# The opening of a fused attention kernel: scale moved into the row maximum, first weights in four pieces, statistics reordered

## The edit

The scale leaves the weights and biases and becomes the constant of the row maximum of attention A (-SCALE_A in place of -1). All POOL scalings of `raw` and of the query bias go, those of the seven later groups too. The first weight tile is loaded as four transfers and split in four pieces, which become steps of their own: piece 0 ahead of the first transposes, piece 1 before the first projections, pieces 2 and 3 behind them. The statistics of batches 1 to 3, and their reciprocal deviation, move behind the first projections. The output bias and the identity get semaphores of their own, and the mask is loaded later.

```diff
@@ plan() @@
     do("stats", 0)
     do("rstd", 0, 4)
     do("a_norm", 0)
-    for b in range(1, BATCH):
-        do("stats", b)
-    do("rstd", 4, NT)
+    do("a_w0", 0)
     for f in range(KT):
         do("a_turn", 0, f)
-    do("a_w0")
+    do("a_w0", 1)
     for which in range(2):
         do("a_proj", 0, which)
         after(1, "a_proj_lo", 0, which)
+    do("a_w0", 2)
+    do("stats", 1)
     flush()
+    do("a_w0", 3)
+    for b in range(2, BATCH):
+        do("stats", b)
+    do("rstd", 4, NT)
...
@@ transfers @@
             load_x(0)
-            e.dma_start(ident_f[:, :], ident).then_inc(dma_const, 16)
+            e.dma_start(ident_f[:, :], ident).then_inc(dma_ident, 16)
+            for part in range(4):
+                cols = slice(512 * part, 512 * part + 512)
+                e.dma_start(raw[:, cols], wa[0][:, cols]).then_inc(dma_w0[part], 16)
+            e.dma_start(bias[:, :, :], ba).then_inc(dma_bias, 16)
             e.dma_start(mask[:, SEQ - P:SEQ], mask_tri).then_inc(dma_const, 16)
-            e.dma_start(raw[:, 0:GWORDS], wa[0]).then_inc(dma_w[0], 16)
-            e.dma_start(bias[:, :, :], ba).then_inc(dma_bias, 16)
...
@@ TensorE, a_proj; a_v waits for piece 2, a_out for piece 3 @@
-                    q.wait_ge(*w_split.after(g, 3))
+                    q.wait_ge(*w_split.after(g, 3 if g else which))
...
@@ ScalarE @@
                 elif step == "a_w0":
-                    q.wait_ge(dma_w[0], 16)
-                    q.wait_ge(*scaled.after())
-                    copy(W_hi[:, 0, :], raw[:, 0:GWORDS]).then_inc(w_first_high.next(), 1)
-                    q.wait_ge(dma_bias, 32)
+                    (part,) = k
+                    cols = slice(512 * part, 512 * part + 512)
+                    q.wait_ge(dma_w0[part], 16)
+                    copy(W_hi[:, 0, cols], raw[:, cols]).then_inc(w_first_high.next(part), 1)
+                    if part == 1:
+                        q.wait_ge(dma_bias, 16)
...
@@ VectorE @@
                 elif step == "a_w0":
-                    q.wait_ge(dma_const, 32)
-                    q.wait_ge(*w_first_high.after())
-                    remainder(W_lo[:, 0, :], raw[:, 0:GWORDS], W_hi[:, 0, :]).then_inc(w_split.next(0, 3), 1)
-                    q.wait_ge(dma_bias, 32)
-                    q.wait_ge(*scaled.after())
+                    (part,) = k
+                    cols = slice(512 * part, 512 * part + 512)
+                    q.wait_ge(*w_first_high.after(part))
+                    remainder(W_lo[:, 0, cols], raw[:, cols], W_hi[:, 0, cols]).then_inc(w_split.next(0, part), 1)
+                    if part == 1:
+                        q.wait_ge(dma_const, 16)
+                        q.wait_ge(dma_bias, 16)
+                        q.wait_ge(*mask_zero.after())
...
-                    e.tensor_tensor_reduce(s_ap, s_ap, mask[:, SEQ - cols:SEQ], -1.0, 3.0e38, ALU.add, ALU.min,
+                    e.tensor_tensor_reduce(s_ap, s_ap, mask[:, SEQ - cols:SEQ], (-SCALE_A, -1.0)[w], 3.0e38, ALU.add, ALU.min,
...
@@ GpSimd @@
-            e.memset(mask[:, 0:SEQ - P], 0.0)
-            e.wait_ge(dma_bias, 32)
-            e.wait_ge(dma_w[0], 16)
-            e.tensor_scalar(bias[:, 0, :], bias[:, 0, :], SCALE_A, None, ALU.mult)
-            e.tensor_scalar(raw[:, 0:512], raw[:, 0:512], SCALE_A, None, ALU.mult).then_inc(scaled.next(), 1)
+            e.memset(mask[:, 0:SEQ - P], 0.0).then_inc(mask_zero.next(), 1)
...
                 elif step == "a_wsplit":
-                    if part == 0:
-                        e.tensor_scalar(raw[:, cols], raw[:, cols], SCALE_A, None, ALU.mult).then_inc(
-                            w_scaled.next(g, part), 1)
-                        q.wait_ge(*w_scaled.after(g, part))
```

More of the change, by code:

```diff
@@ L433, in hybrid_program @@
         dma_x = [sem(f"x_loaded{b}") for b in range(BATCH)]
-        dma_const = sem("masks_loaded")
+        dma_const = sem("mask_loaded")
+        dma_ident = sem("identity_loaded")
         dma_small = sem("mix_tables_loaded")
@@ L437, in hybrid_program @@
         dma_w = [sem(f"wa_loaded{g}") for g in range(NG)]
+        dma_w0 = [sem(f"wa_first_loaded{part}") for part in range(4)]
         dma_bias = sem("biases_loaded")
+        dma_bo = sem("bo_loaded")
         dma_bw = sem("b_weights_loaded")
@@ L448, in hybrid_program @@
             tally(n) for n in ("stats_summed", "stats_aggregated", "eps_added", "std_rooted", "rstd_inverted"))
[L449 to L452, removed]
+        xn_made, xn_turned, xt_high, xt_low = (
+            tally(n) for n in ("xn_made", "xn_turned", "xt_high", "xt_low"))
+        w_first_high, w_high, w_split, o_biased = (
+            tally(n) for n in ("wa_first_high", "wa_high", "wa_split", "x_biased"))
         first_norm = tally("b_first_normed")
+        mask_zero = tally("mask_zero")
+        mask_zero.expect()
         projected, qk_high, qk_low, v_made, v_high, v_low = (
@@ L528, in hybrid_program @@
             elif step == "a_w0":
-                scaled.expect()
-                w_first_high.expect()
-                w_split.expect(0, 3)
+                w_first_high.expect(*k)
+                w_split.expect(0, *k)
             elif step == "a_bias":
@@ L534, in hybrid_program @@
             elif step == "a_wsplit":
-                if k[1] == 0:
-                    w_scaled.expect(*k)
                 w_high.expect(*k)
@@ L766, in _ @@
             load_x(0)
-            e.dma_start(ident_f[:, :], ident).then_inc(dma_const, 16)
+            e.dma_start(ident_f[:, :], ident).then_inc(dma_ident, 16)
[3 more added lines that the diff above has]
+            e.dma_start(bias[:, :, :], ba).then_inc(dma_bias, 16)
             e.dma_start(mask[:, SEQ - P:SEQ], mask_tri).then_inc(dma_const, 16)
-            e.dma_start(raw[:, 0:GWORDS], wa[0]).then_inc(dma_w[0], 16)
-            e.dma_start(bias[:, :, :], ba).then_inc(dma_bias, 16)
             for b in range(1, BATCH):
                 load_x(b)
-            e.dma_start(bo_bc[:, :], bo.to_broadcast([P, DM])).then_inc(dma_bias, 16)
+            e.dma_start(bo_bc[:, :], bo.to_broadcast([P, DM])).then_inc(dma_bo, 16)
             for dst, src in ((wv_t_sb, wv_t), (router_sb, router), (conv_sb, conv_w)):
@@ L777, in _ @@
             for step, *k in STEPS:
-                if step == "a_w0":
+                if step == "a_w0" and k[0] == 3:
                     q.wait_ge(*w_split.after(0, 3))
@@ L848, in columns @@
                 return last
-            e.wait_ge(dma_const, 32)
+            e.wait_ge(dma_ident, 16)
             for step, *k in STEPS:
@@ L872, in _ @@
                     s = g % 2
-                    q.wait_ge(*w_split.after(g, 3))
+                    q.wait_ge(*w_split.after(g, 3 if g else 2))
                     q.wait_ge(*xt_low.after(b, 1))
@@ L909, in _ @@
                     s = (u // BATCH) % 2
+                    q.wait_ge(*w_split.after(u // BATCH, 3))
                     kb = free_bank(step, u, half)
@@ L1713, in _ @@
                     q.wait_ge(*xt_low.after(b, 1))
+                    q.wait_ge(dma_bo, 16)
                     e.tensor_tensor(tiles, tiles, bo_bc[:, :].unsqueeze(1).to_broadcast([P, 4, DM]),
```

## The computation

```python
def _L0_attn_a_ref(x, W_Q, W_K, W_V, W_O, b_Q, b_K, b_V, b_O):
    ATTN_SCALE = np.sqrt(D_HEAD).astype(np.float32)
    q = jnp.einsum('bpd,hde->bphe', x, W_Q) + b_Q
    k = jnp.einsum('bpd,hde->bphe', x, W_K) + b_K
    v = jnp.einsum('bpd,hde->bphe', x, W_V) + b_V
    scores = jnp.einsum('bqhe,bkhe->bhqk', q, k) / ATTN_SCALE
    causal = jnp.tril(jnp.ones((S, S), bool))
    scores = jnp.where(causal, scores, IGNORE)
    attn = jax.nn.softmax(scores, axis=-1)
    z = jnp.einsum('bkhe,bhqk->bqhe', v, attn)
    return jnp.einsum('bqhe,hed->bqd', z, W_O) + b_O

x = x + _L0_attn_a_ref(_layernorm(x), ...)
x = x + _L0_ffn_ref(_layernorm(x), ...)
x = x + _L0_attn_b_ref(_layernorm(x), ...)
x = x + _L0_ffn_ref(_layernorm(x), ...)
```

## Where the time went without the edit

| what | value |
|---|---|
| median time of 3 runs | 1414.08 us (1413.75 to 1414.71) |
| profiled execution, its own time | 1413.31 us |
| span of the profiled execution | 1411.5 us |
| PE busy | 1257.3 us (89%) |
| DVE busy | 1025.5 us (73%) |
| ACT busy | 851.0 us (60%) |
| POOL busy | 684.4 us (48%) |
| chain that ended last | PE 61%, DVE 21%, ACT 11%, POOL 3%, issue 3%, DMA 1% |

### Profiler output for the unedited kernel

How to read it: one execution, slowest core, us unless ns; L and a number is a source line. 1 busy time by engine, 2 the same in 40 slices (tenths; PEclk the granted TensorE clock), 3 DMA queues, 4 the chain that set the end, 5 groups by cost and what they waited for, 6 DMA issues and landing times.

```text
span 1411.5 us, 23470 instructions
## 1 busy us (share of the span) xinstructions
PE 1257.3 (89%) x8128; PEld 1090.0 (77%) x8128; DVE 1025.5 (73%) x2881; ACT 851.0 (60%) x2224; POOL 684.4 (48%) x713
## 2 busy tenths in 40 slices
PE   3899999999999999999966946999989989997784
PEld 2789999999999999999856835677677767775784
DVE  5776666666666666667737976788878868885596
ACT  2656665666666566666554524778768767775661
POOL 1734435253442624423438653556556556774453
PEclk9999999999999999999988978999999999999896
DMA  4000000000000000100021120000000000000001
GB/s 136 1 31 1 31 1 31 1 1 31 1 31 1 1 31 1 31 1 1 1 68 38 38 89 1 1 1 1 1 2 1 1 1 1 1 1 1 1 15 46
DMA packets 16198, 23.88 MB, mean 17 GB/s; under 512 B 5840, under 2 KB 13392, under 8 KB 15056
## 3 DMA queue, kind: packets, MB, share of 16 engines
q1 hardware_dynamic: 16080, 22.37, 5.1%
HBM read 20.27 MB, written 2.10 MB: 16 GB/s over the span
## 4 chain that ended last, share of the span: by engine, by line
PE 61%; DVE 21%; ACT 11%; POOL 3%; issue 3%; DMA 1%; POOLq 0%; SPq 0%; DVEq 0%; ACTq 0%
PE bank L827 16%; PE bank L829 16%; PE bank L828 16%; PE bank L838 6%; PE bank L1065 4%; ACT b_probs L1132 3%; DVE bank L1405 2%; DVE m_oo L1568 2%; DVE b_qr L1660 2%; DVE stats L1331 1%; DVE b_Ul L1343 1%; ACT b_Qh L1088 1%; DVE b_Ql L1343 1%; ACT b_PT L1088 1%; DVE OP_lo L1343 1%
## 5 line engine op out<-in xcount | busy, mean ns | idle before, releaser
L1741 POOL TENSOR_TENSOR a_probs<-a_probs,a_rinv 128x128 f32<-128x128 f32 (+3 forms) x256 | 184.2, 720 | 393.1 <-DVE a_rinv L1412 393.1
L1405 DVE CUSTOM_DVE_ANT_0 bank<-bank,mask 128x128 f32<-128x128 f32 (+3 forms) x512 | 249.3, 488 | 9.7 <-PE bank L829 7.9
L1132 ACT ACTIVATE a_probs<-bank,a_negmax 128x128 f32<-128x128 f32 (+3 forms) x256 | 135.2, 528 | 171.0 <-DVE a_negmax L1405 171.0
L1741 POOL TENSOR_TENSOR b_probs<-b_probs,b_rinv 128x256 f32<-128x256 f32 (+2 forms) x192 | 166.2, 872 | 132.8 <-DVE b_rinv L1412 126.3
L1132 ACT ACTIVATE b_probs<-bank,b_negmax 128x128 f32<-128x128 f32 (+3 forms) x256 | 134.7, 526 | 69.1 <-DVE b_negmax L1405 68.4
L838 PE MATMUL bank<-ident_f,b_probs 128*128 128x128 f32 x640 | 118.3, 283 | 19.9 <-ACT b_PT L1088 18.5
L1343 DVE TENSOR_TENSOR a_PTl<-bank,a_PTh 128x128 fp32r<-128x128 f32 (+3 forms) x256 | 124.3, 486 | 8.9 <-ACT a_PTh L1088 0.3
L1088 ACT ACTIVATE a_PTh<-bank 128x128 fp32r<-128x128 f32 (+3 forms) x256 | 110.2, 431 | 31.4 <-PE bank L838 31.2
L1088 ACT ACTIVATE b_PT<-bank 128x128 f32<-128x128 f32 (+3 forms) x256 | 110.6, 433 | 12.0 <-PE bank L838 11.9
L838 PE MATMUL bank<-ident_f,a_probs 128*128 128x128 f32 x640 | 112.8, 275 | 5.6 <-DVE a_PTl L1343 5.6
L827 PE MATMUL bank<-OP_hi,a_W_hi 128*128 128x512 f32 x256 | 105.4, 412 | 13.7 <-DVE a_W_lo L1343 12.6
(11 more groups left out here) (187 smaller groups left out, 4187.5 us busy)
## 6 DMA issues: line engine op xcount, KB each, us to landing
raw<-wa SPq DMA_DIRECT2D x8, 1024.0 KB, 4.8
X<-x SPq DMA_DIRECT2D x4, 512.0 KB, 8.4
b_wo<-wout_b SPq DMA_DIRECT2D x4, 512.0 KB, 4.2
out<-X SPq DMA_DIRECT2D x16, 128.0 KB, 1.8
b_qbt<-wqb_t SPq DMA_DIRECT2D x8, 128.0 KB, 2.5
b_wqraw<-wqb_pe SPq DMA_DIRECT2D x8, 128.0 KB, 4.1
raw<-wmix SPq DMA_DIRECT2D x2, 384.0 KB, 4.3
b_tabs<-rope_tab SPq DMA_DIRECT2D x1, 768.0 KB, 4.3
```

The costliest lines, as they stand in the source:

```text
L1132: e.activation(probs[:, n % 2, i, 0:cols], bank[kb][:, 0:cols], ACT.Exp, bias=negmax[:, n % 8, i:i + 1], scale=-1.0, accum_out=rowsum[:, n ...
L1405: e.tensor_tensor_reduce(s_ap, s_ap, mask[:, SEQ - cols:SEQ], -1.0, 3.0e38, ALU.add, ALU.min, (a_negmax, b_negmax)[w][:, n % 8, i:i + 1]). ...
L1741: e.tensor_tensor(pr, pr, (a_rinv, b_rinv)[w][:, n % 8, i:i + 1].to_broadcast([P, cols]), ALU.mult).then_inc(normed[w].next(n, i), 1)
```

## Measured

The kernel needs nearly the same time, 0.21% less.

| | before | after |
|---|---|---|
| median of 19 runs each | 1413.57 us (1412.25 to 1415.77) | 1410.49 us (1409.07 to 1413.52) |
| ratio after to before | | 0.9979, 95% interval 0.9972 to 0.9986 |
| span of the profiled execution | 1411.5 us | 1408.7 us |
| POOL busy | 684.4 us | 672.5 us |
| DVE busy | 1025.5 us | 1023.5 us |

The account below looks back on a forecast made before the run. VectorE's queue was taken to bound the opening, TensorE the kernel from about 96 us. The opening's 3.0 to 3.6 us, taken as 3.6, plus nothing from the vanished scalings, gave 1410.4 us, range 1407.8 to 1413.2.

Parts of the forecast that it names:

- The chain to the first maxima: Opening: projection near 12, VectorE resumes near 18.1, first row maximum 27.1 instead of 30.16, second 30.8 instead of 34.40.
- The cost of a weight piece: Opening, VectorE: each weight remainder takes a quarter of 3.59 us, two of them 1.8 us.
- The lead is passed on until TensorE fills up: After the first maxima: VectorE and ScalarE pass the opening's lead to each other, so 3.6 us was taken.
- The vanished scalings give nothing: Later weight groups: dropping seven GpSimd scalings gives nothing, because they lie beside a full TensorE.
- The slower way that was named: Fill: TensorE idles some 5 us, then half clock; 3.6 us won become some 3 lost, near 1417; slower 0.05.
- the main term: Opening: earlier projection and row maxima bring 3.0 to 3.6 us, taken as 3.6, reaching the end nearly whole.

## Review

### Why the prediction was right, and which steps were off

The forecast was 1410.4 us, faster by 3.6; measured were 1410.49 and 3.08 us. That the time was hit to 0.1 us is in part luck: the forecast started from 1414.08 us for the kernel before, the median of three runs, and 19 runs gave 1413.57. The main cause of the gain is the place of the later statistics. Behind the first projection instead of ahead of it they let the projection start at 12.04 instead of 23.25 us, and they hide TensorE's slow stretch that follows. With the statistics alone put back ahead of the transposes the kernel took 1417.15 us, slower than before, and its lead in attention A, once TensorE is full (how much earlier than in the kernel before a unit starts, read at 126 us), went from +2.87 to -3.00 us.

- **The chain to the first maxima was right.** Forecast: projection near 12, VectorE held up until ScalarE's copy of the third weight piece at 18.1, first row maximum of the scores 27.1, second 30.8. Measured: 12.04, 18.53, 27.02, 30.44.
- **The cost of a weight piece was mis-sized, harmlessly.** A quarter of the old 3.59 us, 0.9 us, was put in; a piece takes 0.69. The 3.59 us were not the instruction's length: with GpSimd's addition moved away from it in the kernel before, the same remainder took 2.29 us.
- **"The lead is passed on until TensorE fills up" failed.** 3.96 us of lead ahead of VectorE's normalisation of batch 2, at 44 us in the changed kernel, became 2.87. Its four instructions take 1.38 us beside an idle GpSimd and took 3.50 us here, beside GpSimd's weight split; in the kernel before they took 2.53.
- **"The vanished scalings give nothing" failed for one of the seven.** Later groups indeed lie beside a full TensorE, and from 100 us on the lead does not change, but the scaling of the second group stood at 42 us, where VectorE sets the pace. With GpSimd's 1.49 us per group put back as a multiplication by 1 the kernel took 1408.73 us instead of 1410.49 and its lead grew from 2.87 to 5.50: the normalisation fell to 2.40 us, TensorE's pause behind it from 4.06 to 2.96, and the granted clock between 48 and 56 us stayed at 1.00 where it had been 0.84 and 0.73. The scale change alone, on the kernel before, made it slower (1416.17 us, ratio 1.0018), and 1.0 us of its loss stands at the same normalisation.
- **The slower way that was named is real, and was avoided by the order.** The forecast feared that TensorE, idle for some 5 us between the keys and the first scores, would then run at half its clock through the fill. TensorE paused 5.14 us and ran at granted clocks of 0.50 and 0.64 from 20 to 28 us. It cost little because VectorE had the statistics to do meanwhile. With the statistics put back early, a pause of 3.44 us and a clock of 0.50 fell on the path, and a lead of 1.5 us at the first maximum was -0.8 at the second.
- **Two of the four weight pieces stood in a bad place.** VectorE waited 6.04 us for a copy that stands behind the keys in ScalarE's queue. With all four pieces ahead of the projection that wait is gone and the first maximum came 2.0 us earlier (25.07 against 27.02), though the projection starts 2.4 us later. The kernel took 1409.07 us, which is not clear of 1410.49 by the intervals. With the wait filled by two pieces and two batches of statistics it took 1406.01 us.

So the forecast met the time because the main term was right and two errors partly met: the chain was worth 4.0 us, not 3.6, and about 1.1 of it was lost again, which left 2.87.

The Trainium skill, page "SBUF — State Buffer", section "Who interferes with whom", says that VectorE and GpSimd share one pair of ports to SBUF, that an instruction of the one which needs it holds it to its end and the other waits in full, and that a VectorE instruction with two SBUF inputs meets only GpSimd instructions that read SBUF. The traces agree: in the kernel with the wait filled and GpSimd's weight split moved, a remainder with two SBUF inputs that began 0.28 us behind a GpSimd addition of 2.38 us (14.86 and 14.58) took 2.65 us, close to the 2.10 us until the addition's end plus the 0.66 us that it takes alone.

What is left open: the lead in the two mixers and in attention B moves by 1 to 2 us from execution to execution, in stretches where the granted clock is below 1.00 (0.87 and 0.84 from 690 to 900 us, before and after). And three executions, one of the unchanged kernel among them, ran 0.02 us per unit slower from 126 us on than the others. No run here tells why.

### What to carry to other kernels

When a stage is brought forward, follow the engine that has to do its leftovers, and put into its idle time work that has no need to wait: filling VectorE's 6 us of waiting with two batches of statistics and two weight pieces took the lead in attention A from 2.87 to 7.49 us and the kernel from 1410.49 to 1406.01 us. Removing work from an engine off the path moves its later work, and what that collides with has to be read at the new place: setting GpSimd's weight split apart from VectorE's normalisation as well brought 1402.82 us, and moving its first addition away from VectorE's remainder too 1402.40 us, 0.88% under the kernel before. Long instructions that look expensive may be waiting; compare the same shape elsewhere in the trace before splitting them.

### What the runs showed of the hardware that was not expected

- An instruction's duration in the profile includes waiting for the other engine: the 128x2048 remainder is listed with 3.59 us beside a GpSimd addition and with 2.29 us without, and no idle time is shown ahead of it.
- The order of two starts 0.3 to 0.4 us apart, set by when one small transfer landed, decided in two executions whether a 128x512 remainder took 0.66 us (ahead of GpSimd's addition) or 2.65 us (behind it). A kernel with that race spread over 6.0 us in six executions (1400.45 to 1406.41), with the addition moved away over 2.0 us in four (1401.73 to 1403.73); that the race makes the spread is not shown.
- The length of TensorE's pause at batch 2 does not tell alone what clock follows. After 2.96 us the granted clock stayed at 1.00 and after 4.06 us it fell to 0.84 and 0.73; but after 2.65 us, with the weight split set apart, it was 0.68 from 48 to 52 us, and after 2.64 us, in the kernel with the lowest median, 1.00.
- At the start of each kernel the matmuls of the first projection stood 0.43 us apart and later 0.23, and how many did so differed between executions (eight in one execution of the kernel before, nine in another, all twelve with the scale change alone). That moved the first maximum by up to half a microsecond.
